# Cell passes of a graph network: TensorE loads the next group's schedule words behind the second visit's matmuls instead of ahead of the last gather chunk

### Which function is being tuned?

```python
# third layer, two of these in a row
msg = h[src]
agg = jax.ops.segment_sum(msg, dst, num_segments=n_nodes)
deg = jax.ops.segment_sum(jnp.ones((src.shape[0], 1), h.dtype), dst, num_segments=n_nodes)
return h @ W_self + (agg / jnp.maximum(deg, 1.0)) @ W_neigh + b
# fourth layer (loops over all nodes are added to the edges)
msg = norm[:, None] * h[row]
agg = jax.ops.segment_sum(msg, col, num_segments=N)
```

### Which lines change?

TensorE's `following()`, the load of five registers with the schedule words of the next group, stood in the loop over chunks, between chunk n_pick-2 (with its four segment matmuls) and the last chunk. It now stands behind the conditional second visit and ahead of the condition for the third. Where no present group exists (the very first call), it stands at the end of the gathering. The other engines' loads, and all waits and matmuls, stay as they were.

```diff
@@ -1389,15 +1389,16 @@
                                 hold(pe, s_evicted, (g0 + r) * n_pick + (c + 3))
                                 last = segment(ps_first[k], k, 0, picked[k], rows_of,
                                                range(c * PICK, (c + 1) * PICK if c < n_pick - 1 else SLOTS_OF))
-                            if c == n_pick - 2 and there(it, r, 1):
-                                following()
                         if not there(it, r, 0):
+                            following()
                             return
                         last.then_inc(s_sum, 1)
                         every = range(SLOTS_OF)
                         with pe.If(low + 1 < end):
                             reach(pe, s_add_more, more + (low + 2))
                             segment(ps_extra[0], k, 1, picked[k], rows_of, every).then_inc(s_sum_more, 1)
+                        if there(it, r, 1):
+                            following()
                         with pe.If(low + 2 < end):
                             with pe.Fori(low + 2, end, 2) as w:
                                 reach(pe, s_hot_more, pairs + w)
```

### Where does the old version spend its time?

How to read it: one execution, slowest core, us unless ns; L and a number is a source line. 1 busy time by engine, 2 the same in 40 slices (tenths; PEclk the granted TensorE clock), 3 DMA queues, 4 the chain that set the end, 5 groups by cost and what they waited for, 6 DMA issues and landing times. The chain is left out here.

```text
span 10182.0 us, 263147 instructions
## 1 busy us (share of the span) xinstructions
PE 5313.5 (52%) x94327; PEld 4117.3 (40%) x94328; DVE 4466.6 (44%) x12946; ACT 1981.0 (19%) x3084; POOL 3264.9 (32%) x3400
## 2 busy tenths in 40 slices
PE   1323223222434444444444446666588768885887
PEld 1222222222223333333333336555455555664565
DVE  3333333333633333333333358777667750354145
ACT  0111111111211111111111100000154325443543
POOL 4665666666044444444444410000000000000100
PEclk9555555555655555555555557777699979996999
DMA  2222222222022222222222212222364326553654
GB/s 72 48 47 46 47 48 48 47 47 47 20 63 59 59 57 59 59 59 59 57 59 59 59 34 78 83 80 79 117 227 178 137 107 226 203 175 132 225 194 160
DMA packets 310309, 931.79 MB, mean 92 GB/s; under 512 B 85284, under 2 KB 110500, under 8 KB 278425
## 3 DMA queue, kind: packets, MB, share of 16 engines
q1 hardware_dynamic: 175524, 794.74, 23.1%
q0 software_dynamic: 107552, 114.03, 6.0%
q10 hardware_dynamic: 26656, 16.06, 0.5%
HBM read 724.40 MB, written 200.13 MB: 91 GB/s over the span
## 5 line engine op out<-in xcount | busy, mean ns | idle before, releaser
L556 POOL DMA_INDIRECT store<-table,store x3136 | 3043.5, 971 | 2702.9 <-DVE store L689 1745.6
L709 PE MATMUL ps_all<-store 128*128 128x65 bf16 (+1 forms) x18816 | 1481.9, 232 | 3097.0 <-issue 2635.9
L709 PEld LDWEIGHTS ps_all<-store 128*128 128x128 bf16 x18816 | 1099.2, 122 | 3440.5 <-issue 3438.7
L1214 PE MATMUL ps_all<-store 128*128 128x192 bf16 x13416 | 1478.5, 253 | 203.2 <-issue 78.8
L637 DVE TENSOR_TENSOR agg<-ps_all,agg 128x130 f32 (+1 forms) x392 | 113.9, 291 | 3164.3 <-PE ps_all L709 2395.1
L1284 ACT CAST store<-ps_all 128x768 bf16<-128x768 f32 x1350 | 1062.6, 799 | 1363.5 <-PE ps_all L1366 1312.5
L1214 PEld LDWEIGHTS ps_all<-store 128*128 128x128 bf16 x13416 | 1072.6, 99 | 517.1 <-issue 494.0
L1242 POOL DMA_INDIRECT store<-table_b,spill_row x225 | 213.6, 949 | 2206.4 <-PE ps_all L1366 2045.9
L1310 DVE TENSOR_SCALAR store<-lanes,turned 128x256 bf16<-128x256 bf16 x4446 | 887.1, 281 | 26.9 <-DVE turned L1306 22.2
L731 PE MATMUL ps_all<-wide,store 128*128 x9408 | 539.5, 241 | 460.1 <-DVE store L644 408.9
L731 PEld LDWEIGHTS ps_all<-wide,store 128*128 128x128 bf16 x9408 | 506.1, 131 | 492.9 <-issue 492.8
(11 more groups left out here) (228 smaller groups left out, 5329.0 us busy)
## 6 DMA issues: line engine op xcount, KB each, us to landing
store<-pairs_d SPq DMA_DIRECT2D x150, 1664.0 KB, 7.2
pairs_d<-store SPq DMA_DIRECT2D x75, 1664.0 KB, 6.2
store<-in_dst_rows SPq DMA_DIRECT2D x196, 512.0 KB
store<-lows_d SPq DMA_DIRECT2D x75, 784.0 KB, 5.2
store<-in_edge_attr SPq DMA_DIRECT2D x196, 256.0 KB
store<-table,store POOLq DMA_INDIRECT x3136
store<-cells_d SPq DMA_DIRECT2D x114, 392.0 KB
turned<-cells_d SPq DMA_DIRECT2D x111, 392.0 KB
```

Of the source, the lines that this page charges most:

```text
L556: nc.gpsimd.indirect_dma_start(rows_f[:, g % SLOTS, j, :], None, table, bass.IndirectOffsetOnAxis(ap=src[:, g * TILES + j:g * TILES + j + ...
L709: last = nc.tensor.matmul(ps_pair[r % 2][:, b * width:(b + 1) * width], onehot[r % 2][b][:, j, :], value[r][:, j, i, 0:width], start=(b == ...
L1214: last = nc.tensor.matmul(to, pairs_hot[k][:, q, half * P:(half + 1) * P], rows[:, q, :] if q < SLOT_TILES else spill, start=(q == 0), sto ...
```

### What were the times without the change?

| | |
|---|---|
| time, median of three runs | 10181.66 us |
| lowest and highest | 10168.81 and 10191.72 us |
| time of the profiled execution | 10183.68 us |
| span of the profiled execution | 10182.0 us |
| PE busy | 5313.5 us (52%) |
| PEld busy | 4117.3 us (40%) |
| DVE busy | 4466.6 us (44%) |
| ACT busy | 1981.0 us (19%) |
| POOL busy | 3264.9 us (32%) |
| first and last matmul of L1214 start at | 7349.7 and 10139.6 us |

### What did the forecast say?

The prediction took TensorE's idle gaps as nearly all that could shorten; 45 us from the last two passes plus about 5 from the first, less about 10 for single-visit groups, gave 40 us gained: 10142 us, range 10075 to 10205.

### Did it help?

Run time stayed within half a per cent, up by 0.4%.

The kernel became slower: 10223.06 us (median of 9 runs, 10204.51 to 10233.98) against 10179.63 us (median of 10 runs of before, 10168.02 to 10199.02), ratio 1.004 with a 95% interval of 1.003 to 1.005. The loss is 43.4 us.

The account below looks back on a forecast made before the run.

Parts of the forecast that it names:

- TensorE's gaps are what can be shortened: Third cell pass: TensorE's matmuls busy 523.09 of 600 us at full clock, so its idle gaps are nearly all that can shorten.
- The first pass hides part of any change, and gives about 5 us: First cell pass: VectorE also builds the one-hot blocks there and hides part of any gain; about 5 us gained.
- The load costs the gap in front of which it stands, 0.29 us: Ahead of the last chunk's two gather matmuls: moving the load away gives back its 0.29 us of issue.
- There is spare cover behind the second visit, since the sequencer runs ahead of the array there: Behind the second visit: no gap despite branch and waits, so the sequencer runs ahead; long matmuls cover more than short gather ones.
- The gap of 0.35 us ahead of the second visit shrinks by 0.2 us: Ahead of the second visit: the sequencer reaches its branch earlier, shortening the 0.35 us gap by 0.2 us.
- Some is given back at the end of the group; net 0.3 us gained in 150 groups, 45 us in all: Last two passes: a new 0.2 us gap at the group's end, net gain 0.3 us in about 150 groups, 45 us.
- The 0.2 us that single-visit groups were to lose: Groups with a single visit: each loses some 0.2 us, in all about 10 us.
- The strongest counter-case: All 225 groups: load drains the sequencer's lead, exposing branch, back edge and register copies, 0.3 us or more net; 10250 us; slower 0.22.

Follow-up runs that it names:

- the small store: Only 256 of 3328 words of each pair block stored and brought back: 10146.12 us on the kernel before, 10134.24 us on the kernel after.

### Why was the prediction wrong?

The forecast was 10142 us, a gain of 40 us; measured was 10223 us, a loss of 43 us. The main cause of the loss is the register load itself. It is an instruction during which TensorE's sequencer, the part that reads the instructions and hands the matmuls to the array, starts none of its other instructions. It takes 593 ns (median) with no store out of SBUF in flight, and 1.3 to 2.4 us from 0.8 to 4.7 us behind the issue of a 1664 KB store from SBUF to DRAM. The first cell pass issues such a store once a group, to keep the one-hot blocks that VectorE built; the other two passes store none. The loss lies in the first pass's stretch of groups 0 to 31, which have one or two visits each (a visit adds a group's rows into one target window, by 26 matmuls). Ahead of the last gather chunk, 5 of the 31 loads there took over 0.8 us; behind the second visit, 27 did. With only 256 of the 3328 words of each row of these blocks stored, and the load in the new place, the stretch took 303.4 us in place of 349.3. With the load moved in the first pass alone, the kernel took 10214.74 us against 10177.58, the whole loss within its noise; moved in the other two passes alone, 10170.77.

Point by point:

- *TensorE's gaps are what can be shortened.* This held for the second and third pass, where PE is busy 675 of 786 us and 681 of 792 us.
- *The first pass hides part of any change, and gives about 5 us.* This step failed, and with it the sign of the forecast: the pass lost 40.6 us where 5 were to be gained, which makes some 46 of the 83 us between the forecast gain and the measured loss. The prediction took VectorE to hide part of a change in the whole pass. It does in the later part (groups 31 to 74): there 18 of the 43 loads of before took over 0.8 us, and with the small store, where none does, 15.7 us less of loading (25.4 against 41.1 us) made groups 31 to 74 only 3.4 us shorter (612.6 against 616.0). In groups 0 to 31 VectorE is busy 197 of 304 us, and TensorE's gaps are paid in full. The first pass was not looked at by stretches, and it is the only one that stores.
- *The load costs the gap in front of which it stands, 0.29 us.* The load's own duration had no term in the sum. It is 593 ns in the quiet case; the gap was the part that the matmuls queued ahead did not cover. What was moved was therefore twice what the sum had, and not a constant: in the kernel before, it already ranged from 582 to 1798 ns in groups 0 to 31 of the first pass.
- *There is spare cover behind the second visit, since the sequencer runs ahead of the array there.* Not enough. At the group's end in the third pass, a median of 176 ns (212 with the loop's back edge) passed in the kernel before from the start of the last matmul of a two-visit group to that of the first of the next; in the kernel after, 385 ns (951 with the back edge). The records of the sequencer in the trace show why, at a back edge. It was about 1.2 us ahead of the array when it came to the load (load at 9758.34 us, last weight load of the visit at 9759.54 us), and the load with the branches, registers and waits behind it took 2.2 us to the next weight load, at 9760.53 us. So the existing chain had used up the cover, and the load came out whole; without the back edge about a third of it did. With three visits it stayed covered (176 ns, and 410 with the back edge; before 176 and 388), where the third visit's 26 matmuls follow the load. The Trainium skill, "TensorE: Matmul & The Clock Gate", section "Architectural detail: the array is 16× 32×32, not 1× 128×128", gives TensorE's queue 64 entries; no run here shows the depth.
- *The gap of 0.35 us ahead of the second visit shrinks by 0.2 us.* It did not: it is 0.33 us in the kernel after. In the last chunk only four matmuls stand between three waits, and the sequencer comes to the branch as these run out, with or without the load ahead of them.
- *Some is given back at the end of the group; net 0.3 us gained in 150 groups, 45 us in all.* This term was mis-sized, and it holds most of the rest of the error. In the third pass, groups of three visits gained about 0.2 us each (means of 12.05 to 11.89 and 11.75 to 11.52 us, with and without the back edge), two-visit groups lost 0.34 with the back edge and gained 0.10 without it (9.79 to 10.13, 9.78 to 9.68). The 0.2 us that single-visit groups were to lose came true, by the medians (9.04 to 9.28, 9.19 to 9.41). The two passes gained 3.5 us together, not the 45 less the single-visit groups' share.
- *The strongest counter-case: the load uncovers the branch and register work behind it, in all 225 groups, 10250 us.* The uncovering is real, but in the two passes that store nothing the gap that closed outweighed it by 3.5 us. That this case named the side that came true is luck: the kernel became slower by a store that neither it nor the forecast had in view.

Nearly a third of the loss is TensorE's clock. In groups 0 to 31 of the first pass the loads lasted 33.3 us longer in the kernel after than in the same kernel with the small store (52.4 against 19.1), and the same matmuls were busy 13.7 us longer (251.88 against 238.14 us), with the granted clock at 0.86 against 0.91; together 47.0 us, measured 45.9 for the stretch. Single windows show it: the engine idled for 2.8 us, and in the 3.7 us behind that the granted clock was 0.54, most of it at the lower level (1.2 GHz), with 16 gather matmuls in 0.80 us where they take 0.51 us at 2.4 GHz. The Trainium skill, "TensorE: Matmul & The Clock Gate", section "Part 1: The HAM clock gate", says that activity releases the throttle and idleness brings it back; the trace agrees, by that 0.54 against 1.00 before the gap.

The Trainium skill, "DMA: Bandwidth & Descriptors", section "Latency and other measured facts", gives about 600 ns as the floor of a load into registers; for five words the traces agree, with 583 to 608 ns in all 150 loads of TensorE in the two passes of the kernel after that store no pair blocks. For one word they do not: TensorE's three loads of a single word in the kernel before took 311 to 314 ns.

Three things stay open. Why a store out of SBUF delays the load was not tried; the traces show only that transfers into SBUF do not (with the 1664 KB transfers of the pair blocks into SBUF in flight, all 125 of TensorE's register loads that began 3.5 to 4.7 us behind their issue in the kernel before took 607 ns or less). The kernel's longer register loads, in the stages ahead of the cell passes, took 0.6 to 2.2 us and were not sorted by what was in flight. And the 4.8 us that the kernel after lost ahead of the first cell pass were not traced; that part is no steadier than this, its end lies between 7337.9 and 7342.7 us in the four traces with the full store and between 7281.1 and 7313.0 us in the four others.

### What carries over to other kernels?

A load of registers from SBUF is a blocking instruction of 0.6 us and not a free side effect: read its own duration, its maximum too, in every stage where it will stand, before moving it. Look for what else runs at the new place; behind a large store out of SBUF it cost two to four times as much. Whether queued matmuls hide it depends on all the sequencer work that already lives on the same cover, so look for a place with a run of matmuls behind the load: here it stayed covered where a third visit's 26 matmuls followed it. And cut a pass into the stretches that are bound by different engines before calling it covered: here the stretch of groups 0 to 31 paid everything, and the rest of the pass took 5 us less.

### What did the runs show of the hardware?

- A register load (five words, one partition) from SBUF by TensorE or VectorE took 596 ns by the median, 622 at most, more than 5.9 us behind the issue of the last store out of SBUF in the first pass, and 1.3 to 2.4 us, in 94 of 94 cases, from 0.8 to 4.7 us behind the issue of a 1664 KB one. Transfers of the same size into SBUF left it at 592 ns.
- The sequencer's next instruction started 58 ns by the median, and never less than 57 ns, behind the end of the load, in all 450 loads of TensorE in before and after; none of the sequencer's own instructions overlaps it.
- A load of one word, three each in before, took 311 to 314 ns by TensorE and 322 to 332 ns by VectorE.
- A gap of 2.8 us on TensorE cost more than itself: in the 3.7 us behind it the granted clock was 0.54, and four segment matmuls took 0.82 us in place of 0.50; it was 1.00 again from 7493.7 us on.
